# Score strips of 64 partitions, turned scores computed anew with the maxima as a product, and new orders

## The chip, the cores and the metric

One Trainium2 chip, 8 cores, the same program on each. A core takes two of the sixteen batches and exchanges nothing with the others. The metric is the device time in microseconds (us) of the slowest core, as the median over runs.

## What is computed

A decoder of two layers on x of shape (16, 112, 256), with a context of shape (16, 375, 256). Each of the six parts is added to x and reads x layer-normalized. The reference, cut:

```python
# layer 0, causal attention, one head of 64
w = softmax(einsum('bqh,bkh->bqk', q, k) / 8 + mask);  x += einsum('bqk,bkh->bqh', w, v) @ wo + bo
# layer 0, gated cross attention, 16 heads of 16; q from x; k, v from x; ka, va from the context
p  = softmax(einsum('bhqd,bhkd->bhqk', q, k) * 0.25)        # 112 own keys
pa = softmax(einsum('bhqd,bhkd->bhqk', q, ka) * 0.25)       # 375 context keys
gate = sigmoid(g)
x += merge((p @ v) * (1 - gate) + (pa @ va) * gate) @ Wo + bo
# layer 0, butterfly network: 256 -> 1024, ten stages of 2x2 weights, gelu, ten stages, 1024 -> 256
# layer 1, causal attention with rotary positions, 16 heads of 16, no biases
# layer 1, cross attention over the context, 16 heads of 16, q and k divided by their root mean square
scores = einsum('bqhd,bkhd->bhqk', rms(q), rms(k)) * 0.25;  x += einsum('bhqk,bkhd->bqhd', softmax(scores), v)
# layer 1, gated network of width 704 in which x, the hidden values and all weights are rounded to 4-bit floats
x += fp4(silu(fp4(x) @ fp4(w_gate).T) * (fp4(x) @ fp4(w_up).T)) @ fp4(w_down).T
```

The maximum that a softmax subtracts changes its result only by rounding.

## The kernel before

**Order.** Each engine has one list of calls, written out by hand: TensorE's from L648, ScalarE's from L1030, VectorE's from L1445, GpSimd's (L1674 to L1705) and SyncE's transfers (L1711: first, attn, ctx, xaux, xown, cross, up, down, fbias, rope, fp4). Semaphores tie the lists; an engine that waits holds everything behind it. PSUM has 8 banks: pairs of banks 0 to 3 for scores (`take_pair`, L278), banks 4 and 7 in turn for the rest (`take`, L271), banks 5 and 6 for the sums of batch 0 and 1. Arguments (b, ...) are the batch and then head groups or tiles.

**Layer 0's cross attention.** 16 heads of 16 lie as two halves m of 8 heads on 128 partitions. `x_queries` (L1234) spreads each half eight times, with all heads but one zeroed by `pmask`, so that a product over 128 partitions gives the scores of one head. `x_scores(b, g)` (L364) makes two heads at a time: queries on the 112 output partitions, 112 own and 375 context keys in the columns. VectorE takes the negative maxima over the keys (`x_maxima`, L1249), ScalarE the exponentials with the maxima as its bias and the sums as its accumulators (`x_exponentials`, L893), TensorE turns these probabilities 112 queries by 125 keys at a time (`x_turn`, L378), VectorE copies them out (`x_turned`, L1257), and `x_weighted` (L388) multiplies them with the values, in strips of 32 output columns, four strips of the array side by side. Then `factors` and `turn_factors` (L1269, L406) spread and turn the reciprocal sums with the gates, and `scale` (L1285) applies them.

**Layer 1's causal attention** has the same steps, with a mask product in bfloat16 ahead of the scores (`r_scores` L489, `r_maxima` L1358, `r_exponentials` L948, `r_turn_scores` L503, `r_scores_turned` L1365, `r_weighted` L510). **Layer 1's cross attention** takes no maxima, as its queries and keys are normalized: `c_scores` (L550) makes them turned at once, 125 keys by four heads of 112 queries, `c_exponentials` (L986) takes two tiles at a time into a ring of six in `PT`, `c_weighted` (L562) sums with a column of ones beside each value (`c_ones`, L1664), and `c_quotients` (L1304) divides.

**Weights folded on the way.** The butterfly's stages are multiplied into its matrices while the attention runs. GpSimd builds the low stages (`low`, L1607) of both sides and folds the three high stages of the down side (`fold_down`, L1631); VectorE folds the high stages of the up side (`fold_up`, L1322) in six calls and computes the block scales of the 4-bit weights (`m_scales` L1402, `m_powers` L1419), which GpSimd then rounds (`m_weights`, L1650). All of these read and write SBUF alone. Where the second batch begins, VectorE's list reads

```python
fold_up(1, 1)
x_maxima(1, 1)
x_turned(0, 7)
x_maxima(1, 2)
factors("x", 0)
x_turned(1, 0)
fold_up(2, 0)
x_turned(1, 1)
x_maxima(1, 3)
```

and in TensorE's list `x_turn(1, 1)`, `x_scores(1, 4)` and `x_turn(1, 2)` stand one behind the other.

Of the kernel before, what the change touches and what calls it, by code (L numbers as in the profile page):

```python
# [14 lines left out]
BF16 = mybir.dt.bfloat16  # L15
# [9 lines left out]
NK = TC // KT  # L25
KD = D // 128
H, HD = 16, 16
R, NU = 4, 4
NG = H // 2
# [22 lines left out]
    "base": (("ident", 128), ("pmask", 2 * R), ("causal", T),  # L52
# [34 lines left out]
class Banks:  # L87


    def __init__(self, s):  # L90
        self.s, self.uses, self.fills, self.use = s, {}, {}, {}

    def emptied(self, bank, name, fill=1):

        n = self.uses.get(bank, 0)
        self.uses[bank], self.fills[bank] = n + 1, self.fills.get(bank, 0) + fill
        self.use[name] = bank, self.fills[bank], n + 1
        return self.s(f"bank{bank}_read"), n
# [12 lines left out]

    def done(self, name):

        return self.s(f"bank{self.use[name][0]}_read"), self.use[name][2]
# [5 lines left out]
def build(nc, a, out):  # L120
    with ExitStack() as ctx:
# [4 lines left out]
        bk = Banks(s)  # L126
        PS = ctx.enter_context(nc.psum_tensor("PS", [128, 8, 512], F32))

        RING, SUMS = (4, 7), (5, 6)

        pack, col = {}, {}
        pk_first = sb("pk_first", [128, R * T])
        for name, parts in PACKS.items():
            width = sum(n for _, n in parts)
            pack[name] = pk_first[:, 0:width] if name == "first" else sb("pk_" + name, [128, width])
# [8 lines left out]
        ident, pmask, headsum = col["ident"], col["pmask"], col["headsum"]  # L144
# [15 lines left out]
        causalb = sb("causalb", [T, T], BF16)  # L160
# [5 lines left out]
        Q = sb("Q", [128, NB, NU, R, T])  # L166
        K = sb("K", [128, NB, KD, T + TC])
        c_K = sb("c_K", [128, NB, KD, TC])

        V = sb("V", [KT, NB, NK + 1, H, 32])  # L170

        negmax = sb("negmax", [T, NB, NU, R, 2])
        den = sb("den", [T, NB, 2, H])
        wide = sb("wide", [T, NB, 2, H, HD])
        wideT = sb("wideT", [128, NB, 2 * KD * T])
        part = sb("part", [128, 2 * KD * T])
        zeros = wideT[:, 0, 0:256].bitcast(BF16)

        P = sb("P", [T, R, (NK + 1) * KT])

        PT = sb("PT", [128, 2 * (NK + 1), R * T])
# [21 lines left out]
        P1 = PT[:].rearrange("p i t -> p (i t)")  # L203
# [10 lines left out]
        gu_end = KD * 2 * FF  # L214
        r_p = [pack["up"][0:T, gu_end + u * R * T:gu_end + (u + 1) * R * T] for u in range(NU - 1)] + [pk_first[0:T, 0:R * T]]
        r_pT = [pack["attn"][0:T, 0:R * T], pack["down"][0:T, NTD * D:NTD * D + R * T]]
# [12 lines left out]
        h_gate, h_prod = [[Q[0:T, b].rearrange("p u r t -> p (u r t)")[:, i * FF:(i + 1) * FF] for b in range(NB)] for i in range(2)]  # L229
# [13 lines left out]
        def own(ap):  # L243

            return ap.rearrange("p (g x) d -> p g (x d)", x=2).rearrange("p g (f d) -> p g f d", d=HD)[:, :, 0:4:3, :]

        def queries(b, m):

            return Q[:, b, 2 * m:2 * m + 2].rearrange("p u r t -> p (u r) t")

        def head(u, r):
            return 8 * (u // 2) + 2 * r + u % 2
# [15 lines left out]
        def tensor(pe):  # L268
            ring, pairs = [0], [0]

            def take(name):  # L271

                bank = RING[ring[0] % 2]
                ring[0] += 1
                pe.wait_ge(*bk.emptied(bank, name))
                return bank

            def take_pair(name):  # L278

                bank = 2 * (pairs[0] % 2)  # L280
                pairs[0] += 1
                pe.wait_ge(*bk.emptied(bank, name))
                return bank

            def spin(times, n):

                for _ in range(times):
                    pe.matmul(PS[:, SUMS[1], 0:n], zeros[:, 0:128], zeros[:, 0:n], start=True, stop=True)

            def turn_tokens(st, n, b):  # L290

                bank = take(f"{st}_tr{b}")
                pe.wait_ge(s("n_xn%d" % b), n + 1)
                for k in range(KD):
# [3 lines left out]
            def context_keys(st, w, b, m):  # L298
                bank = take(f"{st}_ck{b}{m}")
# [5 lines left out]
            def context_values(st, w, b, t):  # L305
                bank = take(f"{st}_va{b}{t}")
# [6 lines left out]
            def a_project(b):  # L313
                pe.wait_ge(*bk.done(f"a_tr{b}"))
                pe.wait_ge(*bk.emptied(2 + b, f"a_qk{b}"))
                for i in range(2):
                    for k in range(KD):
                        last = pe.matmul(PS[0:HS, 2 + b, i * T:(i + 1) * T], a_wqk[:, k, i * HS:(i + 1) * HS], xnT[:, k, tokens(b)],
                                         start=k == 0, stop=k == KD - 1)
                last.then_inc(*bk.full(f"a_qk{b}"))  # L320
                pe.wait_ge(*bk.emptied(b, f"a_v{b}"))
                for k in range(KD):
                    last = pe.matmul(PS[0:T, b, 0:HS], xnT[:, k, tokens(b)], a_wv[:, k, :], start=k == 0, stop=k == KD - 1)
                last.then_inc(*bk.full(f"a_v{b}"))

            def a_scores(b):
# [1534 lines left out]
```

## Time and profile before

| | |
|---|---|
| median of 3 runs | 246.31 us (244.86 to 247.08) |
| the profiled execution, from its first to its last instruction, slowest core | 245.0 us |
| TensorE busy, products | 206.5 us (84%), 1397 |
| TensorE busy, loading weights | 136.5 us (56%), beside the products |
| VectorE busy | 167.8 us (68%) |
| ScalarE busy | 115.4 us (47%) |
| GpSimd busy | 102.9 us (42%) |

Busy shares are means over stretches that have different limits. A group of products is written "out<-in, partitions in \* partitions out, partitions x columns, xcount"; on the other engines the tile written and the tiles read, with partitions x elements. "Idle before" is the time for which the engine stood just ahead of the row, with what ended it.

### The profile page before, as it was taken

How to read it: one execution, taken by the hardware profiler on the slowest of the kernel's cores; microseconds unless marked ns; L12 is line 12 of the kernel's file. 1: busy time of each engine (PE TensorE's matmuls, PEld its weight loads, DVE VectorE, ACT ScalarE, POOL GpSimd, SP SyncE). 2: the span in 40 equal slices, each digit the busy share in tenths (PEclk: the TensorE clock that was granted, in tenths of full speed). 3: DMA queues.
4: the chain of work that ended last, by engine and by line, in shares of the span. 5: the costliest groups of instructions: out<-in, count | busy, mean ns of one | idle time of the engine just before them, and what ended most of it. 6: DMA issues, size and time to landing. Idle time of an engine off the chain costs nothing.

```text
span 245.0 us, 3862 instructions; the slowest of 8 cores (241.8 to 245.0 us)
## 1 busy us (share of the span) xinstructions
PE 206.5 (84%) x1397; PEld 136.5 (56%) x1397; DVE 167.8 (68%) x318; ACT 115.4 (47%) x369; POOL 102.9 (42%) x72
## 2 busy tenths in 40 slices
PE   8779999929701999899999998979889999997665
PEld 2654765606401565567887865768545565654342
DVE  3113585899999889978767577768844417279970
ACT  3303328823550558746564653757446445642310
POOL 8200579999996003073972550004603400003720
PEclk9958999995985599999999999999999999999997
DMA  6999997000000000000000000000000000000000
GB/s 124 272 336 331 330 331 272 0 0 3 0 0 0 0 3 0 1 3 0 4 0 4 0 0 3 0 0 1 3 0 4 0 0 3 3 0 0 0 19 19
DMA packets 2258, 12.66 MB, mean 52 GB/s; under 512 B 256, under 2 KB 960, under 8 KB 1600
## 3 DMA queue, kind: packets, MB, share of 16 engines
q1 hardware_dynamic: 2096, 12.21, 15.8%
q8 instruction: 11, 0.18, 0.3%
q10 hardware_dynamic: 144, 0.21, 0.3%
q14 instruction: 7, 0.06, 0.1%
HBM read 12.19 MB, written 0.23 MB: 51 GB/s over the span
## 4 chain that ended last, share of the span: by engine, by line
PE 52%; DVE 31%; issue 5%; DMA 4%; ACT 3%; POOL 2%; SPq 1%; DVEq 0%
PE PS L558 8%; PE PS L375 8%; DVE pk_up L1327 5%; DMA pk_xaux<-xaux 4%; PE PS L308 4%; PE PS L385 4%; DVE m_sc L1413 3%; PE PS L499 3%; PE PS L401 2%; PE PS L301 2%; PE PS L572 2%; DVE negmax L1254 2%; DVE PT L1267 2%; PE PS L644 2%; DVE m_sc L1411 2%
## 5 line engine op out<-in xcount | busy, mean ns | idle before, releaser
L903 ACT ACTIVATE P<-PS,negmax 112x112 f32<-112x112 f32 x64 | 28.8, 464 | 24.2 <-DVE negmax L1254 21.7
L385 PE MATMUL PS<-pk_base,P 112*125 112x112 f32 x128 | 19.2, 296 | 17.9 <-DVE PT L1267 17.8
L1658 POOL TENSOR_TENSOR pk_xown<-pk_xown 128x704 f32<-128x704 f32 x6 | 10.1, 1676 | 55.2 <-DVE pk_xown L1424 55.2
L375 PE MATMUL PS<-K,Q 128*112 128x487 f32 x64 | 32.4, 633 | 0.2 <-DVE Q L1239 0.2
L385 PEld LDWEIGHTS PS<-pk_base,P 112*125 112x125 f32 x128 | 17.7, 205 | 24.1 <-DVE PT L1267 20.3
L1254 DVE TENSOR_REDUCE negmax<-PS 112x2 f32<-112x224 f32 (+1 forms) x32 | 19.7, 656 | 4.8 <-PE PS L375 4.8
L558 PE MATMUL PS<-Q,c_K 128*125 128x448 f32 x48 | 20.5, 553 | 0.0
L1267 DVE COPY PT<-PS 125x448 f32<-125x448 f32 x32 | 18.3, 614 | 0.8 <-PE PS L385 0.8
L1327 DVE SCALAR_TENSOR_TENSOR pk_up<-f_g,pk_up 128x257 f32<-128x257 f32 x16 | 17.1, 1126 | 0.0
L375 PEld LDWEIGHTS PS<-K,Q 128*112 128x112 f32 x64 | 11.3, 193 | 9.8 <-issue 8.9
L260 POOL TENSOR_TENSOR K<-K,V 112x352 f32<-112x352 f32 x3 | 2.7, 891 | 33.1 <-DVE V L1396 33.1
L992 ACT ACTIVATE PT<-PS 125x896 f32<-125x896 f32 x12 | 11.0, 915 | 8.7 <-PE PS L558 8.0
L903 ACT ACTIVATION_READ_ACCUMULATOR P<-PS,negmax 112x1 f32 x64 | 13.2, 206 | 0.0
L558 PEld LDWEIGHTS PS<-Q,c_K 128*125 128x125 f32 x48 | 8.3, 187 | 6.0 <-issue 5.7
L308 PE MATMUL PS<-pk_xaux,pk_ctx 128*125 128x256 f32 x24 | 8.4, 483 | 2.9 <-DMA pk_xaux<-xaux 2.8
L1660 POOL TENSOR_TENSOR pk_xown<-pk_xown 128x704 f32<-128x704 f32 x6 | 10.1, 1690 | 0.5
L1184 DVE TENSOR_SCALAR xn<-X,meanvar,rstd 112x256 f32<-112x256 f32 x12 | 6.2, 521 | 5.9 <-ACT rstd L856 5.8
L622 PE MATMUL PS<-pk_up,xnT 128*112 128x352 f32 x32 | 9.8, 459 | 0.0
L860 ACT ACTIVATE f_g<-PS 128x257 f32<-128x257 f32 (+1 forms) x12 | 5.5, 457 | 9.0 <-PE PS L431 5.1
L1656 POOL TENSOR_TENSOR pk_xown<-pk_fp,m_sc 128x704 f32<-128x704 f32 x6 | 8.4, 1393 | 3.2 <-DVE m_sc L1417 3.0
L854 ACT ACTIVATE logvar<-meanvar,eps 112x1 f32<-112x1 f32 x12 | 3.5, 295 | 12.7 <-DVE meanvar L1178 12.6
L957 ACT ACTIVATE pk_up<-PS,negmax 112x112 f32<-112x112 f32 x24 | 8.1, 358 | 2.2 <-DVE negmax L1362 2.2
(211 smaller groups left out, 495.4 us busy)
## 6 DMA issues: line engine op xcount, KB each, us to landing
pk_fp<-fp SPq DMA_DIRECT2D x1, 2112.0 KB, 35.1
pk_up<-up SPq DMA_DIRECT2D x1, 2084.0 KB, 22.2
pk_down<-down SPq DMA_DIRECT2D x1, 2072.0 KB, 28.5
pk_xown<-xown SPq DMA_DIRECT2D x1, 1282.0 KB, 14.6
pk_rope<-rope SPq DMA_DIRECT2D x1, 1024.0 KB, 30.2
pk_cross<-cross SPq DMA_DIRECT2D x1, 768.0 KB, 16.0
pk_ctx<-ctx SPq DMA_DIRECT2D x1, 750.0 KB, 8.8
pk_xaux<-xaux SPq DMA_DIRECT2D x1, 649.0 KB, 10.8
```

The source lines that it names most:

```text
L308: last = pe.matmul(PS[0:KT, bank, 0:D], ctxT[:, b, k, t * KT:(t + 1) * KT], w[:, k, :], start=k == 0, stop=k == KD - 1)
L375: last = pe.matmul(PS[0:T, bank + i, 0:T + TC], Q[:, b, u, 2 * half + i, :], K[:, b, u // 2, :], start=True, stop=True)
L385: last = pe.transpose(PS[0:KT, bank, t * T:(t + 1) * T], P[:, 2 * (g % 2) + i, t * KT:(t + 1) * KT], ident[0:T, 0:T])
L558: last = pe.matmul(PS[0:KT, bank + i, 0:R * T], c_K[:, b, u // 2, t * KT:(t + 1) * KT], Q[:, b, u].rearrange("p r t -> p (r t)"), start=Tr ...
L622: last = pe.matmul(PS[0:T, bank + gu, 0:FH], xnT[:, k, tokens(b)], m_wgu[:, k, gu * FF + h * FH:gu * FF + (h + 1) * FH], start=k == 0, sto ...
L903: last = act.activation(P[:, r, at:at + n], PS[0:T, bk.at(name) + i, lo:lo + n], ACT.Exp, bias=negmax[:, b, u, r, w:w + 1], accum_out=den[ ...
L992: act.activation(PT[0:KT, n % 6:n % 6 + 2, :], PS[0:KT, bk.at(name):bk.at(name) + 2, 0:R * T], ACT.Exp).then_inc(*bk.read(name))
L1254: last = v.tensor_reduce(negmax[:, b, u, 2 * half:2 * half + 2, w], PS[0:T, bank:bank + 2, lo:hi], AX.X, ALU.max, negate=True)
L1267: v.tensor_copy(tiles, PS[0:KT, bk.at(name), 0:(NK + 1) * T].rearrange("p (t q) -> p t q", q=T)).then_inc(*bk.read(name))
L1327: last = v.scalar_tensor_tensor(out=new[:, t, :], in0=old[:, t, :], scalar=f_highc[:, j, t, 0:1], in1=f_part[:, t, :], op0=ALU.mult, op1=A ...
L1658: gp.tensor_tensor(xr, xr, magic, ALU.add).then_inc(s("m_rounded"), 1)
L1660: gp.tensor_tensor(xr, xr, magic, ALU.subtract).then_inc(s("m_rounded"), 1)
```

## The change

1. The two batches' queries are spread four times and not eight. A head group is now a strip: heads 0 to 3 and 4 to 7 of a half lie on partitions 0 to 63 and 64 to 127, and each score product contracts over 64 partitions, two products of a pair addressing the two strips of the array.
2. The scores computed with queries on the output partitions now serve for the maxima alone. The maxima are turned by a product (`turn_maxima`), and VectorE makes of them `bias`, in bfloat16, as a coarse part and a remainder (`shifts`). A second product of keys and queries gives the scores turned (`x_turned_scores`, `r_turned_scores`), with the bias added in the same bank by a bfloat16 product with `select`. ScalarE takes the exponential of two banks at a time straight into the ring `PT` (`exponentials`), for all three attentions.
3. The sums come from a column of ones beside each value, in all three: `sums_out`, `turn_sums`, `quotients`, and, where an output matrix follows, `turn_values`. Gone are `x_turn`, `x_turned`, `x_exponentials`, `r_turn_scores`, `r_scores_turned`, `r_exponentials`, `turn_factors`, `factors`, `scale`, `c_gathered`, `c_output`, `c_quotients`, `c_ones` and two memsets.
4. Every bank is named in the order, and all orders are new.

```diff
+            def x_scores(b, m, r, bank):
...
+                for i in range(NS):
+                    last = pe.matmul(PS[0:T, bank + i, 0:T + TC], Q[strip(i), b, m, r, :], K[strip(i), b, m, :], start=True, stop=True)
...
-            def x_turn(b, g):
...
-                        last = pe.transpose(PS[0:KT, bank, t * T:(t + 1) * T], P[:, 2 * (g % 2) + i, t * KT:(t + 1) * KT], ident[0:T, 0:T])
...
+            def turn_maxima(st, b, bank):
...
+                for i in range(4):
+                    last = pe.matmul(PS[32 * i:32 * i + 32, bank, 0:T], negmax[:, b, i // 2, :], ident[0:T, 0:T], start=True, stop=True,
+                                     skip_group_check=True)
...
+            def x_turned_scores(b, m, t, bank):
...
+                for i in range(NS):
+                    pe.matmul(PS[0:n, bank + i, 0:R * T], select[strip(i), 2 * min(t, 1) + m, 0:n],
+                              bias[strip(i), b].rearrange("p r t -> p (r t)"), start=True, stop=False)
+                for i in range(NS):
+                    last = pe.matmul(PS[0:n, bank + i, 0:R * T], K[strip(i), b, m, at], Q[strip(i), b, m].rearrange("p r t -> p (r t)"),
+                                     start=False, stop=True)
...
+            def exponentials(st, b, m, t):
...
+                act.activation(PT[0:n, slot], PS[0:n, bk.at(name):bk.at(name) + NS, 0:R * T], ACT.Exp).then_inc(*bk.read(name))
...
+            def shifts(st, b):
...
+                v.tensor_copy(shiftb[:, b, :], turned_max).then_inc(s(f"{st}_shift{b}"), 1)
+                v.wait_ge(s(f"{st}_shift{b}"), 1)
+                v.scalar_tensor_tensor(out=shift[:, b, :], in0=shiftb[:, b, :], scalar=rest, in1=turned_max, op0=ALU.mult,
+                                       op1=ALU.add).then_inc(*bk.read(name))
+                v.wait_ge(*bk.done(name))
+                v.tensor_tensor(bias[:, b], bcast(shift[:, b, :], 1, R), bcast(pick, 2, T), ALU.mult).then_inc(s(f"{st}_bias{b}"), 1)
```

VectorE's and TensorE's new orders around the fold, and what changes for GpSimd and SyncE:

```diff
+            shifts("x", 0)
+            x_maxima(1, 1, 1)
+            x_maxima(1, 0, 1)
+            fold_up(0, 0)
+            x_maxima(1, 1, 2)
+            x_maxima(1, 0, 2)
+            x_maxima(1, 0, 3)
+            x_maxima(1, 0, 0)
+            x_maxima(1, 1, 0)
+            fold_up(0, 1)
+            x_maxima(1, 1, 3)
+            fold_up(1, 0)
+            context_values("c", 0, 1)
+            shifts("x", 1)
...
+            turn_maxima("x", 0, 6)
+            fold_up(2, 3)
+            x_scores(1, 0, 2, 4)
+            x_scores(1, 1, 1, 2)
+            x_scores(1, 0, 1, 6)
+            x_turned_scores(0, 1, 2, 0)
+            x_turned_scores(0, 1, 0, 2)
+            x_turned_scores(0, 1, 1, 0)
+            x_turned_scores(0, 0, 1, 6)
+            x_scores(1, 1, 2, 2)
+            x_turned_scores(0, 0, 0, 0)
+            x_scores(1, 1, 0, 6)
+            x_scores(1, 0, 3, 2)
...
-            for j in range(HIGH):
-                fold_down(j)
...
-            c_ones(0)
-            m_weights(0)
...
+            add_bias("x_xb", 1, 0, col["x_bo"], "ld_xown")
+            add_bias("x_xb", 1, 1, col["x_bo"], "ld_xown")
+            f_low(1)
...
+            down_bias()
+            d_low(6)
+            fold_down(0, 0)
...
+            f_add_bias(0)
+            m_weights(0, 0)
...
-            for name in ("first", "attn", "ctx", "xaux", "xown", "cross", "up", "down", "fbias", "rope", "fp4"):
+            for name in ("first", "attn", "ctx", "xaux", "xown", "up", "down", "fbias", "cross", "rope", "fp4"):
```

`turn_gate_up` moves from the last cross attention to the front of layer 1's causal attention, and most of the second cross attention's keys and values to between the parts of the first.

## Rows read from the trace of the kernel before

**Rows 1.** The table of cores: span and mean granted clock of TensorE.

```profile
core 4: 245.0 us, clock 0.937
```

**Rows 2.** Stretches: length, busy PE, PEld, DVE, ACT, POOL, clock, DMA share, GB/s.

```profile
32.90:78.80 45.90, 28.04 (x129) 16.77 (x127) 41.84 (x42) 21.31 (x77) 42.85 (x21) 0.84 0.19 66
78.80:129.00 50.20, 48.50 (x435) 34.21 (x435) 42.17 (x85) 30.47 (x106) 20.04 (x14) 0.94 0.01 1
129.00:183.50 54.50, 49.78 (x338) 36.95 (x335) 39.57 (x75) 29.36 (x109) 14.96 (x11) 1.00 0.00 1
183.50:213.40 29.90, 29.78 (x280) 17.05 (x278) 11.46 (x30) 16.40 (x27) 4.75 (x3) 1.00 0.01 2
213.40:245.00 31.60, 21.94 (x90) 13.32 (x88) 21.48 (x53) 7.66 (x19) 8.01 (x9) 0.95 0.03 7
```

**Rows 3.** Timeline from 44 us, three engines: start, length, engine, line, operation, shapes.

```profile
48.09 4.51 POOL L1648 TENSOR_TENSOR d_w<-d_w,pk_down 128x2048 f32<-128x2048 f32 x1
48.77 3.87 DVE L1413 TENSOR_SCALAR m_sc<-m_sc 128x44 f32<-128x44 f32 x1
...
57.80 11.22 DVE L1327 SCALAR_TENSOR_TENSOR pk_up<-f_g,pk_up 128x257 f32<-128x257 f32 x4
...
72.57 4.50 POOL L1648 TENSOR_TENSOR d_w<-d_w,pk_down 128x2048 f32<-128x2048 f32 x1
...
78.84 2.02 PE L385 MATMUL PS<-pk_base,P 112*125 112x112 f32 x8 [12.66 <-DVE PT L1267]
...
81.88 1.67 DVE L1327 SCALAR_TENSOR_TENSOR f_g<-pk_up 128x257 f32<-128x257 f32 x4
```

**Rows 4.** TensorE's groups by line and shape: count, busy, mean ns, idle before.

```profile
L558 PE MATMUL PS<-Q,c_K 128*125 128x448 f32 x48 | 20.5, 553 | 0.0
...
L499 PE MATMUL PS<-K,Q 128*112 128x112 f32 x64 | 7.6, 261 | 0.0
```

**Rows 5.** Timeline of TensorE from 80 us: start, length, line, operation, shapes.

```profile
80.65 3.46 PE L375 MATMUL PS<-K,Q 128*112 128x487 f32 x4
...
85.26 1.13 PE L385 MATMUL PS<-pk_base,P 112*125 112x112 f32 x8
86.32 0.97 PE L401 MATMUL PS<-PT,V 125*32 125x112 f32 x32
87.22 1.89 PE L375 MATMUL PS<-K,Q 128*112 128x487 f32 x4
88.95 1.03 PE L385 MATMUL PS<-pk_base,P 112*125 112x112 f32 x8
89.81 1.80 PE L375 MATMUL PS<-K,Q 128*112 128x487 f32 x4
91.45 1.02 PE L385 MATMUL PS<-pk_base,P 112*125 112x112 f32 x8
```

**Rows 6.** ScalarE's and VectorE's groups by line and shape, same columns as rows 4.

```profile
L903 ACT ACTIVATE P<-PS,negmax 112x375 f32<-112x375 f32 x32 | 18.4, 574 | 0.0
L903 ACT ACTIVATION_READ_ACCUMULATOR P<-PS,negmax 112x1 f32 x64 | 13.2, 206 | 0.0
L903 ACT ACTIVATE P<-PS,negmax 112x112 f32<-112x112 f32 x32 | 11.3, 354 | 24.2 <-DVE negmax L1254 21.7 <-PE PS L385 2.6
L992 ACT ACTIVATE PT<-PS 125x896 f32<-125x896 f32 x12 | 11.0, 915 | 8.7 <-PE PS L558 8.0 <-PE PS L572 0.6
...
L1267 DVE COPY PT<-PS 125x448 f32<-125x448 f32 x32 | 18.3, 614 | 0.8 <-PE PS L385 0.8
...
L1239 DVE SCALAR_TENSOR_TENSOR Q<-PS,pk_xown,pk_base 128x896 f32<-128x896 f32 x4 | 4.4, 1142 | 0.0
```

**Rows 7.** Timeline of TensorE from 0 and of GpSimd from 30 us, same columns.

```profile
13.86 2.07 PE L308 MATMUL PS<-pk_xaux,pk_ctx 128*125 128x256 f32 x4 [2.84 <-DMA pk_xaux<-xaux]
...
35.26 0.25 POOL L1622 TENSOR_TENSOR d_lowA<-pk_down 128x32 f32<-128x32 f32 x1 [1.14 <-DMA pk_down<-down]
...
40.69 3.75 POOL L1645 TENSOR_TENSOR pk_down<-pk_down 128x1024 f32<-128x1024 f32 x2
```

**Rows 8.** The chain that ended last, its last stretch: start, length, what.

```profile
237.76 4.47 PE PS L644 x12
```

More of the change, by code:

```diff
@@ L360, in x_project, with x_values @@
+            def x_values(b, bank):
+                pe.wait_ge(s("ld_xown"), 16)
+                pe.wait_ge(*bk.done(f"x_tr{b}"))
+                take(f"x_v{b}", bank)
                 for k in range(KD):
@@ L362, in x_project @@
                 last.then_inc(*bk.full(f"x_v{b}"))
-            def x_scores(b, g):
-                u, half = g // 2, g % 2
-                if b == 0 and g < NB:
-                    pe.wait_ge(*bk.done(f"x_q{g}"))
-                    pe.wait_ge(*bk.done(f"x_k{g}"))
-                if g % 4 == 0:
-                    pe.wait_ge(*bk.done(f"x_ck{b}{u // 2}"))
-                bank = take_pair(f"x_d{b}{g}")
-                for i in range(2):
-                    last = pe.matmul(PS[0:T, bank + i, 0:T + TC], Q[:, b, u, 2 * half + i, :], K[:, b, u // 2, :], start=True, stop=True)
-                last.then_inc(*bk.full(f"x_d{b}{g}"))
@@ new lines, in x_turned_scores @@
+            def x_turned_scores(b, m, t, bank):
+                name, (at, n) = f"x_s{b}{m}{t}", keys(t)
+                pe.wait_ge(s(f"x_bias{b}"), 1)
+                take(name, bank, 2)
+                for i in range(NS):
[4 more added lines that the diff above has]
+                                     start=False, stop=True)
+                last.then_inc(*bk.full(name))
@@ new lines, in turn_sums @@
+            def turn_sums(st, b, bank):
+                n = 2 if st == "x" else 1
+                for w in range(n):
+                    pe.wait_ge(*bk.done(f"{st}_pv{b}{1 if st == 'c' else w}"))
+                take(f"{st}_ts{b}", bank, n)
+                for w in range(n):
+                    for i in range(KD * NS):
+                        last = pe.transpose(PS[0:T, bank + w, i * 128:(i + 1) * 128], sums[:, b, w, i * T:(i + 1) * T], ident)
+                last.then_inc(*bk.full(f"{st}_ts{b}"))
@@ new lines, in turn_values, with output @@
+            def turn_values(st, b, bank):
+                pe.wait_ge(*((s(f"x_vals{b}"), 1) if st == "x" else bk.done(f"r_ts{b}")))
+                take(f"{st}_vt{b}", bank)
+                for k in range(KD):
+                    last = pe.transpose(PS[:, bank, k * T:(k + 1) * T], vals[:, b, 0].rearrange("p h d -> p (h d)")[:, k * 128:(k + 1) * 128],
+                                        ident[0:T, 0:T])
+                last.then_inc(*bk.full(f"{st}_vt{b}"))
+            def output(st, b, w, bank):
+                pe.wait_ge(*bk.done(f"{st}_vt{b}"))
+                take(f"{st}_o{b}", bank)
@@ L475, in r_project, with r_values @@
                 last.then_inc(*bk.full(f"r_qk{b}"))
-                bank = take(f"r_v{b}")
+            def r_values(b, bank):
+                pe.wait_ge(s("ld_rope"), 16)
+                pe.wait_ge(*bk.done(f"r_tr{b}"))
+                take(f"r_v{b}", bank)
                 for k in range(KD):
@@ L596, in turn_down, with c_scores @@
-            def turn_down(j):
-                bank = take(f"m_wd{j}")
+            def c_scores(b, m, t, bank):
+                pe.wait_ge(s(f"c_q{b}"), m + 1)
+                pe.wait_ge(*bk.done(f"c_ck{b}{m}"))
+                take(f"c_s{b}{m}{t}", bank, 2)
+                for i in range(NS):
+                    last = pe.matmul(PS[0:KT, bank + i, 0:R * T], K[strip(i), b, m, keys(t)[0]], Q[strip(i), b, m].rearrange("p r t -> p (r t)"),
+                                     start=True, stop=True)
+                last.then_inc(*bk.full(f"c_s{b}{m}{t}"))
```

1679 lines of the change are left out of this document (826 added, 853 removed).

## The prediction

> **What bounds the kernel now.** The table of cores comes first: core 4 is the slowest, 245.0 us [rows 1]; the median of the runs shown is 246.31, so 1.3 us lie around the span, and the sum below is made against the span. The table of stretches [rows 2] shows TensorE busy for nearly all of every stretch from 78.8 to 213.4, and two exceptions. From 32.9 to 78.8 it is busy 28.0 of 45.9 us, while VectorE is busy 41.8 and GpSimd 42.9; from 213.4 on it waits for a chain of VectorE steps. The timeline [rows 3] says what the first exception is: GpSimd folds weights with operations of 1.9 to 4.6 us, one behind the other, until 77.1. A VectorE operation on 44 numbers that reads only SBUF starts 0.7 us after such an operation and ends with it, 3.87 us later; four products of fold_up take 11.22 us, and 1.67 once GpSimd is idle. So a VectorE operation whose inputs all lie in SBUF ends no sooner than the GpSimd operation in progress, while copies out of PSUM do not suffer. TensorE then waits 12.66 us for a VectorE copy of turned probabilities.
>
> The Trainium skill (SBUF — State Buffer, "SBUF: two separate sides") calls this an exclusive lock on a shared port pair, taken by a VectorE operation with two SBUF inputs or in a two-port mode; the trace agrees, with 3.87 us for 44 numbers, and the sum stays the same.
>
> **The change part by part.** TensorE first. A float32 product is two instructions, each of 0.84 ns per column: four score instructions of 487 columns go from start to start in 1.64 us [rows 5].
> - *Score strips.* Before, 16 steps of 4 such instructions take 16 x 1.64 = 26.2 us. After, each pair is two products on 64 partitions each, in two halves of the array. No row shows two halves side by side. Nearest are the weighted sums, in four strips of 32 output columns: 32 instructions of 112 columns, 94 ns alone, in 0.90 us [rows 5], which is four at once. Bounds: a pair costs one product (0.82) or two (1.64). I take one, by that row: 13.1 us, saving 13.1. The second cross attention's 48 instructions of 448 columns [rows 4] fall likewise from 48 x 0.373 = 17.9 to 9.0, and the causal scores from 64 x 0.094 + 8 x 0.19 = 7.5 to 4.5 (the eight are bfloat16 mask products, which keep their price).
> - *Turned probabilities.* 128 transposes go (16 x 0.86 = 13.8 us, [rows 5]) with 32 VectorE copies (18.3 us, [rows 6]). In their place stand 16 turned score pairs: 448 columns twice (0.75) plus a bfloat16 product of 448 columns at half the price, 0.19; 16 x 0.93 = 14.9. In the causal layer 4 x 1.31 = 5.3 (two mask products more) stand for 3.5 of transposes.
> - *Exponentials.* ScalarE was busy 18.4 + 11.3 = 29.7 us with the two forms of L903, beside reading 64 accumulators; now 16 steps at the price of L992, 0.915 [rows 6], take 14.6. VectorE is out of the loop scores, exponential, weighted sum.
> - *Added:* per batch and layer a product that turns the maxima (0.2), three VectorE steps (copy, combine, spread: 0.25 + 0.25 + 0.57, half of L1239's 1.14 for half its elements, [rows 6]), sums copied out (0.6), turned (0.44 to 0.88), divided (0.7 to 1.7) and values turned back. The query spreading is halved, 12 x 0.55 saved. The negative maxima themselves cost the same.
> - *Changes of strip form.* Full, 64-row and 32-column instructions alternate. In [rows 5] 32 narrow instructions need 0.90 and not 0.76, and the full group ahead of and behind them 0.10 more each: 0.34 for two changes. I count 44 changes before and 71 after: 0.17 each, +4.6 us.
>
> The Trainium skill (TensorEngine Tiling (Array Packing), "Key Properties") says that a change of tiling mode drains TensorE; the rows agree, at 0.17 us. The page TensorE: Matmul & The Clock Gate, "Measured speedup vs the span model", gives 3.07 times for four row tiles; an estimate by its efficiency for two strips, 1.53 times, would put the sum near 227, a rival below.
>
> **The sum, by landmarks.**
> 1. *First cross scores.* The wait for the context weights until 13.8 [rows 7] stays. But both causal score products now lie ahead of it, the second batch's normalization no longer trails behind the first, half the query spreading gates the start, and one projection is moved behind: 30.0, not 32.9.
> 2. *Second batch's maxima turned.* GpSimd's up-fold waits now for both normalizations of the layer (about 25.7), its weights landing earlier, as the 0.75 MB pack is behind them. It ends near 31.5; the down pack lands 2.3 us sooner than the 35.2 of [rows 7], and the fold of 36.4 us (40.7 to 77.1, [rows 3, 7]) begins 1.8 us sooner and ends near 75.2. (One more addition now stands in the down chain.) VectorE meets it three times. The bias product of batch 0 (due 46.4) waits up to 4.5 us. fold_up(0,0) then needs four ends of GpSimd operations, until about 65; x_maxima(1,1,2) stands behind it, and TensorE at x_scores(1,0,3) behind that, idle some 8.6 us. fold_up(0,1) stands ahead of x_maxima(1,1,3) and passes only after 75.2, so that the maxima are done at 77.6 and turned at 78.2. Work upstream can't move this point; batch 0 is wholly scored and weighted by then, which before it is only in part.
> 3. *Last weighted sum of cross attention.* Left: 8 turned pairs 7.5, 9 weighted groups 3.4, keys, values and squares of the next cross attention 6.3, down-fold 3.4, up-turns 1.8, turns and output 2.1: 24.5; 14 changes of form 2.5; waits at fold_up(2,*) 2.7. 78.2 + 29.7 = 107.9. Before: 129.0.
> 4. *First scores of the last attention.* Expansion and contraction 12.8, remaining keys and values 6.4, projections 5.1, gate and up weights turned (moved here) 2.7, causal scores 4.5 and 5.3, weighted 1.5, the rest 8.7: 47.0. 27 changes 4.6. Waits where a batch's chain maxima, shift, exponential, sums, quotients, values has no cover: 7.2. 58.8 in all, 166.7; before 54.5 us (129.0 to 183.5), with less in it.
> 5. *Last context sum.* 12 pairs 9.0, weighted 4.5, the rest 2.2, changes 2.0, waits 1.2: 18.9 against 29.9 [rows 2]. ScalarE's load (12 x 0.915 and 5 others, 16 us) lies just under it. 185.6.
> 6. *Tail.* VectorE's chain is the same; the last half's down product alone remains behind it, 6 of the 12 instructions of 4.47 us [rows 8], partly covered by a ScalarE copy: 1.1 less; one gather is off, 0.3. 30.2 against 31.6: 215.8.
>
> With 1.3 around it: **217 us**.
>
> **Rivals.**
> - *Half overlap.* If the pairs run only 1.5 times as fast as alone, their 43.7 us (13.1 + 14.9 + 9.0 + 6.7) become 58.2; some 4 hide in the waits: 227. For it: two halves write 128 rows each to PSUM, which the narrow strips don't. Against it: four narrow strips lose nothing. 0.12.
> - *Slower.* The halves run one after another: + 43.7, of which 12 hide in waits, 249; and each pair then pays a change of form between its halves, 64 x 0.17 = 11, at most 260. Middle 254. It decides only when the overlap is all but absent. 0.05.
> - *The clock.* In the causal layer TensorE has 26 us of work in some 33, with waits of 1 to 2 us. Behind the 12.66 us of idling the trace has four score instructions in 3.46 us and not 1.80 [rows 3, 5]: 1.2 against 2.4 GHz. In the granted clock the stretch from 129.0 reads 1.00, with waits below 1.5 us. If 8 us of work run at the lower level: 225. 0.11.
> - *No block.* If the fold_up products don't meet GpSimd (the maxima of batch 1 come through by 68), landmarks 2 to 6 move 10 us: 207. Against it stand all four products of [rows 3]. 0.08.
> - *My forecast,* 209 to 222: 0.64.
>
> The range takes all but the serial case and the outer halves of the others: 206 to 229. Faster by over 1% (about what a measurement of this kernel can tell from no change) 0.92, within 1% 0.03, slower 0.05.
>
> **What the new profile would show.** Score instructions of 64 partitions starting in twos a few ns apart; if the second starts 0.4 us later, landmark 1's pairs and all of 3 to 5 are wrong. 32 exponentials over 896 columns at 0.92. A product of the fold of over 2 us, ending with a GpSimd operation, and TensorE idle 6 to 10 us ahead of 67. GpSimd's fold ending at 75. First context scores near 167, last output 216. Wrong would be: a chain that leaves TensorE idle over 12 us in landmark 4, or a stall where a bank is read late by VectorE in the last attention.

## The result, and the profile after

The changed kernel takes 222.6 us (median of 6 runs, 221.5 to 231.9); the kernel before took 246.1 beside it. The ratio is 0.901, 95% interval 0.896 to 0.907. In some executions two or four cores run some 15 us longer at a lower clock from early on; such cores, and in the ratios such executions, are left out below, and the others are called undisturbed. The forecast was 217, range 206 to 229.

The table of cores of the profiled execution (221.94 us) answers to [rows 1]:

```profile
core 0: 214.8 us, clock 0.960
core 1: 220.1 us, clock 0.920
core 2: 219.4 us, clock 0.927
```

Before, all cores ended within 3.2 us of each other, near one clock. Now there are two groups. In the three undisturbed runs 9 of 24 cores end at 218.9 to 220.1 and 15 at 214.2 to 216.5, and the slowest core sets the time. The table of stretches of core 1, cut at the landmarks of the prediction, answers to [rows 2] (columns as there):

```profile
0.00:29.52 29.52, 25.85 (x113) 15.68 (x113) 10.85 (x37) 10.16 (x32) 8.65 (x15) 0.94 0.91 283
29.52:72.81 43.29, 35.26 (x277) 18.86 (x277) 37.19 (x51) 17.05 (x34) 42.50 (x20) 0.95 0.26 92
72.81:104.23 31.42, 30.93 (x273) 20.13 (x273) 20.81 (x43) 19.92 (x38) 5.62 (x4) 0.90 0.00 1
104.23:163.51 59.28, 54.33 (x407) 37.65 (x407) 42.65 (x80) 28.10 (x64) 35.89 (x24) 1.00 0.01 2
163.51:182.34 18.83, 18.52 (x262) 10.95 (x262) 7.42 (x21) 13.59 (x22) 0.00 (x0) 1.00 0.01 2
182.34:220.10 37.76, 26.10 (x80) 15.29 (x80) 21.74 (x51) 7.28 (x17) 8.00 (x9) 0.71 0.02 7
```

| landmark | forecast | core 1 | its step: forecast | measured |
|---|---|---|---|---|
| first cross scores | 30.0 | 29.5 | 30.0 | 29.5 |
| second batch's maxima turned | 78.2 | 73.2 | 48.2 | 43.7 |
| last weighted sum of cross attention | 107.9 | 104.2 | 29.7 | 31.0 |
| first scores of the last attention | 166.7 | 163.5 | 58.8 | 59.3 |
| last context sum | 185.6 | 182.3 | 18.9 | 18.8 |
| end | 215.8 | 220.1 | 30.2 | 37.8 |

The middle came nearly as worked out. Two steps did not: the second is 4.5 us short, the last 7.6 long. The timeline around the first one (three engines, as [rows 3]):

```profile
47.32 2.08 DVE L1317 TENSOR_TENSOR bias<-shift,pk_base 128x448 bf16<-128x448 f32 x1
48.99 6.04 POOL L1660 TENSOR_TENSOR pk_down<-d_w,pk_down 128x1024 f32<-128x1024 f32 x2
51.61 1.67 DVE L1347 SCALAR_TENSOR_TENSOR pk_up<-f_g,pk_up 128x257 f32<-128x257 f32 x4
...
60.74 10.57 DVE L1347 SCALAR_TENSOR_TENSOR pk_up<-f_g,pk_up 128x257 f32<-128x257 f32 x4
63.27 4.01 POOL L1660 TENSOR_TENSOR pk_down<-pk_down 128x1024 f32<-128x1024 f32 x2
67.24 3.78 POOL L1664 TENSOR_TENSOR d_w<-pk_down 128x2048 f32<-128x2048 f32 x1
71.10 4.60 POOL L1667 TENSOR_TENSOR d_w<-d_w,pk_down 128x2048 f32<-128x2048 f32 x1
...
72.81 0.60 PE L393 MATMUL PS<-pk_base,negmax 112*32 112x112 f32 x8 [6.96 <-DVE negmax L1304]
```

The bias product, at 47.32, was held up: it took 2.08 us, and 0.62 at 78.09, with GpSimd idle from 75.7. fold_up(0, 0), at 51.61, was not held up at all: GpSimd was, its two operations taking 6.04 us and not the 4.0 of the same pair at 63.27. fold_up(0, 1), at 60.74, was held up as in [rows 3], and TensorE waited 6.96 us behind it. GpSimd's fold ended at 75.7 (forecast 75.2).

The timeline of TensorE in the last network, first core 1, then core 0:

```profile
200.78 1.35 PE L640 MATMUL PS<-pk_base,V 112*128 112x112 f32 x6 [4.58 <-DVE pk_down L1450]
202.86 5.70 PE L653 MATMUL PS<-pk_down,d_lowA 128*112 128x256 f32 x12 [0.72 <-ACT d_lowA L1056]
208.49 0.63 PE L640 MATMUL PS<-pk_base,V 112*128 112x112 f32 x2
209.74 2.02 PE L653 MATMUL PS<-pk_down,d_lowA 128*112 128x256 f32 x4 [0.62 <-ACT d_lowA L1056]
211.55 0.95 PE L640 MATMUL PS<-pk_base,V 112*128 112x112 f32 x4
213.36 4.00 PE L653 MATMUL PS<-pk_down,d_lowA 128*112 128x256 f32 x8 [0.85 <-ACT d_lowA L1059]
```

```profile
199.23 1.27 PE L640 MATMUL PS<-pk_base,V 112*128 112x112 f32 x6 [4.58 <-DVE pk_down L1450]
201.22 5.39 PE L653 MATMUL PS<-pk_down,d_lowA 128*112 128x256 f32 x12 [0.72 <-ACT d_lowA L1056]
...
209.90 2.13 PE L653 MATMUL PS<-pk_down,d_lowA 128*112 128x256 f32 x8 [0.85 <-ACT d_lowA L1059]
```

Both cores wait 4.58 us ahead of L640, and then run their 12 down products at half the clock. Core 0 has the full clock back by the last 8 products (2.13 us), core 1 never gets it back (4.00 us). Granted clock, core 1, then core 0:

```profile
200.00:205.00 5.00, 3.50 (x11) 2.70 (x12) 4.73 (x10) 0.83 (x3) 2.39 (x3) 0.50 0.02 5
205.00:210.00 5.00, 4.38 (x11) 2.25 (x10) 1.04 (x3) 0.36 (x1) 0.00 (x0) 0.50 0.02 5
```

```profile
200.00:205.00 5.00, 4.28 (x12) 3.02 (x11) 3.86 (x8) 0.83 (x3) 1.20 (x2) 0.50 0.02 3
205.00:210.00 5.00, 3.53 (x15) 1.90 (x15) 0.42 (x1) 0.95 (x3) 0.00 (x0) 0.88 0.08 23
```

0.50 is 1.2 GHz, 1.00 is 2.4. From the last context sum to the end core 0 takes 34.0 us, core 1 37.7.

### The profile page after: what moved, and what is told of

Its sections match the earlier page's. It is cut to its first block, busy times and chain, and to the rows that moved or that the text cites. A ratio compares the mean times of both kernels' runs of the same rounds, so it can differ in the third digit from the quotient of the medians.

```text
span 220.1 us, 3802 instructions; the slowest of 8 cores (214.8 to 220.1 us)
## 1 busy us (share of the span) xinstructions
PE 191.0 (87%) x1406; PEld 118.6 (54%) x1406; DVE 140.7 (64%) x279; ACT 96.1 (44%) x205; POOL 100.6 (46%) x69
## 4 chain that ended last, share of the span: by engine, by line
PE 65%; DVE 24%; ACT 6%; issue 4%; ACTq 0%; DVEq 0%
DVE pk_up L1347 7%; PE PS L308 6%; PE PS L299 5%; PE PS L653 5%; PE PS L588 5%; PE PS L382 5%; PE PS L406 3%; PE PS L490 3%; PE PS L502 3%; PE PS L282 2%; DVE negmax L1304 2%; ACT PT L940 2%; PE PS L430 2%; PE PS L443 2%; PE PS L458 2%
## 5 line engine op out<-in xcount | busy, mean ns | idle before, releaser
L940 ACT ACTIVATE PT<-PS 125x896 f32<-125x896 f32 (+1 forms) x32 | 28.6, 913 | 15.7 <-PE PS L406 8.0
L430 PE MATMUL PS<-PT,V 125*32 125x112 f32 (+1 forms) x512 | 16.2, 266 | 1.1 <-ACT PT L940 1.0
L430 PEld LDWEIGHTS PS<-PT,V 125*32 125x32 f32 (+1 forms) x512 | 12.1, 111 | 7.7 <-issue 4.6
L382 PE MATMUL PS<-K,Q 64*112 64x487 f32 x64 | 15.4, 587 | 0.0
L406 PE MATMUL PS<-Q,K 64*125 64x448 f32 (+1 forms) x64 | 14.9, 536 | 0.0
L653 PE MATMUL PS<-pk_down,d_lowA 128*112 128x256 f32 (+1 forms) x24 | 11.7, 657 | 2.2 <-ACT d_lowA L1056 1.3
L588 PE MATMUL PS<-Q,K 64*125 64x448 f32 x48 | 10.4, 557 | 0.0
L653 PEld LDWEIGHTS PS<-pk_down,d_lowA 128*112 128x112 f32 (+1 forms) x24 | 6.5, 298 | 6.2 <-issue 2.6
L1667 POOL TENSOR_TENSOR d_w<-d_w,pk_down 128x2048 f32<-128x2048 f32 x2 | 9.1, 4565 | 0.2
L382 PEld LDWEIGHTS PS<-K,Q 64*112 64x112 f32 x64 | 5.3, 171 | 6.3 <-issue 4.5
```

Source lines behind the costliest of these rows:

```text
L382: last = pe.matmul(PS[0:T, bank + i, 0:T + TC], Q[strip(i), b, m, r, :], K[strip(i), b, m, :], start=True, stop=True)
L406: last = pe.matmul(PS[0:n, bank + i, 0:R * T], K[strip(i), b, m, at], Q[strip(i), b, m].rearrange("p r t -> p (r t)"), start=False, stop=True)
L430: last = pe.matmul(PS[32 * r:32 * r + 32, bank, (m * NS + i) * T:(m * NS + i + 1) * T], V[0:n, b, t, head(m, i, r), :], PT[0:n, slot, i, r ...
L588: last = pe.matmul(PS[0:KT, bank + i, 0:R * T], K[strip(i), b, m, keys(t)[0]], Q[strip(i), b, m].rearrange("p r t -> p (r t)"), start=True ...
L653: last = pe.matmul(PS[0:T, bank, 0:D], hqT[b][0:n, t, :], m_wdT[0:n, t, :], start=t == 0, stop=t == NTD - 1)
L940: act.activation(PT[0:n, slot], PS[0:n, bk.at(name):bk.at(name) + NS, 0:R * T], ACT.Exp).then_inc(*bk.read(name))
```

## The experiments

Each is an edit of the changed kernel. Twelve ran.

### The strips: do two halves of the array work side by side?

Run serialc:

```diff
-                    last = pe.matmul(PS[0:KT, bank + i, 0:R * T], K[strip(i), b, m, keys(t)[0]], Q[strip(i), b, m].rearrange("p r t -> p (r t)"),
+                    last = pe.matmul(PS[0:KT, bank + i, 0:R * T], K[strip(0), b, m, keys(t)[0]], Q[strip(0), b, m].rearrange("p r t -> p (r t)"),
```

> The changed kernel with both score products of each pair of the last cross attention on the same 64 partitions (the first strip), so that they can't run side by side; the output is not the reference's. Theory 1 (the prediction's: a pair costs one product of 0.75 us because the two strips run side by side): each of 12 pairs takes 1.5 us, the stretch from the first context scores to the last context sum takes 27 to 28 us and not 18.8, a core ends 8 to 9 us later. Theory 2 (the strips share the array only in part, and the gain is elsewhere): less than 5 us.

The stretch from the first context scores to the last context sum (table of stretches), its first four pairs, and the same four in the changed kernel (timelines of TensorE):

```profile
162.18:189.98 27.80, 27.50 (x262) 15.21 (x262) 8.43 (x23) 14.25 (x22) 0.00 (x0) 1.00 0.00 1
```

```profile
162.18 6.28 PE L588 MATMUL PS<-Q,K 64*125 64x448 f32 x16
```

```profile
163.51 3.27 PE L588 MATMUL PS<-Q,K 64*125 64x448 f32 x16
```

27.80 on every core, against 18.83: 8.97 us for 12 pairs, 0.747 each, one product's price. With both products on one strip four pairs take 6.20 from start to the next instruction, with two strips 3.21: two strips are 1.93 times as fast, and not 1.5 times as in the half-overlap rival. The ratio to the kernel before is 0.936 (0.932 to 0.939). The half-overlap rival and the slower one fall: the overlap is whole.

The Trainium skill (TensorEngine Tiling (Array Packing), "Key Properties") says that tiles work independently of each other; the runs agree, with 0.747 us for the second product of a pair once it has to wait for the first and nothing while it has its own strip.

### What a change of strip form costs

Run forms, with the same product ahead of each weighted sum; these stand in banks whose sums are open, and the values of the run are not the reference's:

```diff
                 take(f"c_s{b}{m}{t}", bank, 2)
+                pe.matmul(PS[:, bank, 480:496], zeros[:, 0:128], zeros[:, 0:16], start=True, stop=True, skip_group_check=True)
```

> The changed kernel with one bfloat16 product of 16 columns on the whole array, whose result nobody reads, ahead of each of the 24 calls of c_scores and weighted in the last cross attention. Each stands between instructions on 64 partitions or 32 columns, so it adds about two changes of strip form. Theory 1 (the prediction's 0.17 us for a change): 24 x 0.34 = 8 us, less for the few that stand where the form changes anyway, so the stretch from the first context scores to the last context sum grows from 18.8 to 25 to 27 us and the cores end 6 to 8 us later. Theory 2 (a change is nearly free, and the 0.10 to 0.15 us behind each group in the rows is how the end of a group is drawn): 1 to 2 us.

```profile
163.64:186.60 22.96, 22.96 (x286) 12.16 (x285) 8.43 (x23) 14.13 (x22) 0.00 (x0) 1.00 0.01 1
```

22.96 against 18.83: 4.1 us and neither of the two amounts expected. Start to start, a pair with its extra product takes 1.06 and without one 0.75, so two changes cost 0.31 at most; a weighted tile goes from about 0.43 to 0.64, two changes 0.21. Following the order, the 24 products add 35 changes: 0.12 us each, the product itself included. The forecast had 0.17. This is a mean: by the two differences a change is at most about 0.15 us for the 64-row form and 0.10 for the 32-column form. The ratio to the kernel before is 0.905 (0.900 to 0.911), beside 0.901, though the median undisturbed core ends at 219.6 and not 216.0: in the two undisturbed executions no core ends above 220.6, so none has the long end of core 1 above on top of its 4 us.

### The block between GpSimd and VectorE

Run nofold cuts GpSimd's second and third fold stage (`fold_down` with j of 1 and 2) to 8 numbers an operation; one of its three edited lines, the other two being alike:

```diff
-                    gp.tensor_tensor(new[:], old[:], weight(0), ALU.mult).then_inc(s("d_folded"), 1)
+                    gp.tensor_tensor(*((new[:], old[:], weight(0)) if j == 0 else (new[:, 0:1, 0:8], old[:, 0:1, 0:8], old[:, 0:1, 0:8])), ALU.mult).then_inc(s("d_folded"), 1)
```

> The changed kernel with the second and third stage of GpSimd's fold of the down weights cut to 8 numbers each, so that GpSimd is free from 49 us on and the output is not the reference's. Theory 1 (GpSimd's operations in progress make VectorE's four products of fold_up(0, 1) take 10.57 us and with them TensorE wait 6.96): the products take 1.67 us, the wait goes, the second batch's maxima are turned near 66, the cores end 6 to 8 us sooner (207 to 209 undisturbed). Theory 2 (another limit stands close behind, VectorE's or ScalarE's load up to 104): the wait goes but less than 4 us come through.

```profile
61.60 1.66 DVE L1347 SCALAR_TENSOR_TENSOR pk_up<-f_g,pk_up 128x257 f32<-128x257 f32 x4
```

```profile
66.51 0.39 PE L393 MATMUL PS<-pk_base,negmax 112*32 112x112 f32 x8
66.71 0.57 PE L430 MATMUL PS<-PT,V 125*32 125x112 f32 x16
```

As theory 1 has it: 1.66 us, no wait, maxima turned at 66.5, undisturbed cores mostly at 205 to 207 with the tail's second group at 208 to 210. Median 211.9, ratio 0.860 (0.856 to 0.864). From the first cross scores (26.8 on this core) to the last weighted sum of the cross attention (94.9) it takes 68.2 us where the changed kernel takes 74.7: 6.5 us come through, of a wait of 6.96 and of what the lower clock behind it costs (3 us, below).

Run meet moves fold_up(0, 0):

```diff
-            fold_up(0, 0)
             x_maxima(1, 1, 2)
             x_maxima(1, 0, 2)
+            fold_up(0, 0)
```

> The changed kernel with fold_up(0, 0) behind two more maxima of the second batch, so that it begins near 56 and not at 51.6. Theory 1 (the prediction's: four products of the fold, each ending no sooner than the GpSimd operation in progress): they take 8 to 11 us in place of 1.67, until about 66, the other maxima come behind, TensorE waits some 5 to 8 us more, median 226 to 230. Theory 2 (the 1.67 us show that the products pass when all operands are ready, wherever they stand): they take 1.67 again and the time stays at 222.

Both theories missed, in an instructive way. On seven cores the products took 1.67 us at the new place too, on one 11.00. Timeline of core 0, then of core 2:

```profile
56.34 6.41 POOL L1667 TENSOR_TENSOR pk_down<-pk_down 128x2048 f32<-128x2048 f32 x1
56.71 1.67 DVE L1347 SCALAR_TENSOR_TENSOR pk_up<-f_g,pk_up 128x257 f32<-128x257 f32 x4
```

```profile
55.76 4.50 POOL L1667 TENSOR_TENSOR pk_down<-pk_down 128x2048 f32<-128x2048 f32 x1
57.38 11.00 DVE L1347 SCALAR_TENSOR_TENSOR pk_up<-f_g,pk_up 128x257 f32<-128x257 f32 x4
...
71.31 1.72 PE L430 MATMUL PS<-PT,V 112*32 112x112 f32 x32 [12.63 <-ACT PT L940]
```

Same program, same chip; VectorE arrives 0.37 us after the start of GpSimd's operation and passes four products in a row, while GpSimd's operation grows from 4.50 to 6.41; or it arrives 1.62 us after, and waits. Core 2 ends at 221.4, the seven others at 212.9 to 218.1. On core 0, where VectorE passes, TensorE waits 3.30 and 1.84 us instead of once 6.96, and turns the maxima at the full clock (0.40 us, not 0.60). In two of the four executions no core ends above 217, and the time is 218.6 and 218.8: the ratio of 0.889 (0.885 to 0.893) is of these two. In the two others one core ends at 221.4 or 222.2, and the time is 223.3 and 224.1, so that the median of the four, 221.0, is hardly better than the changed kernel's.

The Trainium skill (SBUF — State Buffer, "Terms") has the loser of the shared port pair wait in full and the pair held for the whole instruction. The rows of both cores agree as to the waiting: 1.91 us more for GpSimd on core 0, about the 1.67 of VectorE's products; 11.00 for VectorE on core 2. As the records have it, though, GpSimd's operation had started 0.37 us before the four products that passed on core 0; whether it held the pair by then, no row shows.

Runs late and late2 leave the work whole and move VectorE's fold_up(0, 1) and fold_up(1, 0) behind the steps for which TensorE waits; late2 also has two steps of the next attention ahead of VectorE's fold_up(1, 1). ScalarE's fold_up(1, 1) stands behind the sums in late, and behind the key norms in late2. Late2's edit, ScalarE first, then VectorE:

```diff
-            fold_up(1, 1)
             sums_out("x", 0, 0)
...
             c_key_norms(0, 1)
+            fold_up(1, 1)
...
-            fold_up(0, 1)
             x_maxima(1, 1, 3)
-            fold_up(1, 0)
...
             c_keys(0, 0)
+            fold_up(0, 1)
+            fold_up(1, 0)
+            context_values("c", 0, 2)
+            c_keys(0, 1)
             fold_up(1, 1)
...
-            context_values("c", 0, 2)
-            c_keys(0, 1)
```

> The changed kernel with fold_up(0, 1) and fold_up(1, 0) behind the second batch's last maxima, its shift and the first batch's quotients on VectorE, and ScalarE's fold_up(1, 1) behind the sums. Theory 1 (what stands between 65.9 and 72.8 is VectorE held up by GpSimd in fold_up(0, 1)): TensorE's wait of 6.96 us goes, the maxima are turned near 66, and the last weighted sum of the cross attention comes 4 to 7 us sooner than 104.2; the end moves as much: median near 217. Theory 2 (VectorE's load until 101 is the bound, and the folds only wait at another place): the wait comes back ahead of the quotients or of turn_up, gain below 2 us.

> As the run late, but ScalarE's fold_up(1, 1), which held its squares of the keys until 79 there (TensorE waited 8.56 us for them), stands behind the first key norms, and VectorE's fold_up(0, 1) and fold_up(1, 0) behind the first c_keys. Theory 1 (VectorE held up by GpSimd is all that keeps TensorE from running on at 66): no wait of TensorE above 3 us between 60 and 90, last weighted sum of the cross attention 4 to 6 us sooner than 104.2, core spans 210 to 213 where the changed kernel has 214.8. Theory 2 (the folds cost VectorE the same wherever they stand, and turn_up or the squares wait instead): gain below 2 us on a core.

In late the maxima are turned at 65.1 to 67.2 on the eight cores, but the wait comes back 14 us later, longer. TensorE, core 7:

```profile
65.97 0.38 PE L393 MATMUL PS<-pk_base,negmax 112*32 112x112 f32 x8
...
79.76 1.62 PE L565 MATMUL PS<-c_scr,pk_base 128*128 128x375 f32 x2 [8.56 <-ACT c_scr L1004]
```

ScalarE's list held its fold_up(1, 1), which needs VectorE's fold_up(0, 1), ahead of the squares. Its one undisturbed run has 221.2, cores at 215.9 to 219.3: no gain, as theory 2 has it. Late2 takes that link away (core 3):

```profile
66.44 0.39 PE L393 MATMUL PS<-pk_base,negmax 112*32 112x112 f32 x8
...
71.51 0.79 PE L565 MATMUL PS<-c_scr,pk_base 128*128 128x375 f32 x2
...
76.58 0.41 PE L450 MATMUL PS<-pk_base,vals 112*128 112x112 f32 x2 [0.43 <-DVE vals L1338]
...
81.03 1.09 PE L458 MATMUL PS<-pk_xown,oT 128*112 128x256 f32 x4 [1.13 <-ACT oT L891]
```

No wait above 1.13 us, the last weighted sum ends at 96.5 and not 104.2, the median is 213.2, ratio 0.866 (0.861 to 0.871). From the first cross scores that is 67.2 us against 74.7; the 7.5 are more than the wait of 6.96, because the clock does not fall either. Behind its wait, the changed kernel needs 9.6 us from the turned maxima (72.81) to the next turned scores (82.44), late2 6.7 for the same instructions (66.44 to 73.09), and TensorE is busy throughout in both. The changed kernel's stretch (core 1) and late2's (core 3), clock third from the end (8 of late2's 58 products began before it):

```profile
72.81:82.44 9.63, 9.63 (x50) 6.83 (x50) 7.40 (x12) 2.39 (x6) 2.89 (x1) 0.68 0.00 0
```

```profile
66.44:73.09 6.65, 6.65 (x58) 4.65 (x51) 4.63 (x7) 1.75 (x5) 6.57 (x3) 1.00 0.00 0
```

Some of the two gains, 6.96 and 3.0, goes to new short waits further on.

Run syncold puts `"cross"` ahead of `"up"` in SyncE's list again.

> The changed kernel with the 768 KB of cross ahead of up and down again in SyncE's list. Theory 1 (the prediction's: GpSimd's fold starts when its weights have landed, and VectorE's fold_up(0, 1) passes with one of its operations): up and down land 2.3 us later, GpSimd's folds and the turned maxima of the second batch come 1.5 to 2 us later, and so does the end. Theory 2 (GpSimd has slack, as it waits for the second normalization and not for up): under 0.5 us, no measurable change.

On core 3 GpSimd waits 1.76 us for up, the maxima are turned at 74.2 to 75.3 on the eight cores (72.2 to 73.1 without the edit), and the median core span over all executions is 217.4 against 216.0. The mechanism shows: the maxima come some 2 us later (forecast 1.5 to 2), the ends of the cores 1.4. In the ratio, 0.906 (0.900 to 0.912) against 0.901, the two intervals overlap, so the time by itself can't tell it.

### The last network: order and clock

Run tail has the old order of batch 0's halves, in TensorE's list

```diff
-            m_product(0, 1, 6)
             m_product(0, 0, 0)
+            m_product(0, 1, 6)
...
-            m_turn_hidden(0, 1, 6)
-            m_turn_hidden(0, 0, 7)
-            m_down(0, 0, 7)
-            m_down(0, 1, 0)
+            m_turn_hidden(0, 0, 0)
+            m_down(0, 0, 1)
+            m_turn_hidden(0, 1, 6)
+            m_down(0, 1, 1)
```

and likewise in the three others; the banks of the last products (the third argument) change with it. Run spin leaves the order and fills the wait:

```diff
             m_product(1, 1, 6)
+            spin(18, 512, 4)
             m_turn_hidden(0, 1, 6)
```

> The changed kernel with the halves of batch 0 in the old order in the last network: (0, 0) ahead of (0, 1) in all four lists, and turned and multiplied one by one. Theory 1 (the new order makes TensorE wait 4.58 us until both halves are rounded, and the granted clock falls to 0.50 behind that wait): the wait is split, products of the first half run in it, the clock stays above 0.9 until VectorE's last rounding, and the time from that rounding to the end is the 8.0 us of before and not 10.7 (core 0) or more (core 1): every core ends near 212 to 213, the median near 215. Theory 2 (the tail is long for another reason, the order is free): the median stays at 222, with cores at 219 to 220 in most runs.

> The changed kernel with 18 bfloat16 products of 512 columns, whose results nobody reads, ahead of the turning of the hidden values; nothing else is changed. Theory 1 (the lower clock is what costs): the clock stays near 1.00 from 200 us on, the 12 down products take 3.3 us and not 5.4 to 5.7, cores end between 212 and 214, the median near 215. If the order of the halves alone costs and the clock does not, the end stays at 214.8 to 220 and the median at 222.

In spin all 22 undisturbed cores end at 211.8 to 214.1: the group at 219 to 220 is gone. Its one undisturbed run has 215.8. TensorE on core 1:

```profile
196.43 4.05 PE L282 MATMUL PS<-bias 128*128 128x512 bf16 x18
201.17 0.77 PE L640 MATMUL PS<-pk_base,V 112*128 112x112 f32 x6 [0.70 <-DVE pk_down L1451]
202.85 3.00 PE L653 MATMUL PS<-pk_down,d_lowA 128*112 128x256 f32 x12 [0.91 <-ACT d_lowA L1057]
...
209.13 2.13 PE L653 MATMUL PS<-pk_down,d_lowA 128*112 128x256 f32 x8 [0.85 <-ACT d_lowA L1060]
```

The 12 down products take 3.00 us in place of 5.39 to 5.70, and the last network 31.3 us on every core in place of 33.8 to 34.0 or 37.4 to 37.7. The clock is shown as the cause: nothing else was changed. Tail splits the wait, but the clock still falls about where it waits 1.50 us (8 down products in 3.3 to 3.8 us, 2.1 at the full clock); 15 of its 26 undisturbed cores end at 210.4 to 212.8 and 11 at 215.0 to 216.7. Theory 1 was half right: less is lost than before, the clock does not stay up.

### Both mended

Late2tail and late2spin join the edits of late2 with those of tail or spin; late2both is late2tail with 18 extra products in two of its waits, 12 and 6.

> The run late2 with the halves of batch 0 in the last network as in the run tail. If both mend separate waits (VectorE held up by GpSimd at 60 to 72; the wait of 4.58 us for both halves ahead of the down product), the gains add: cores at full clock 204 to 205 where late2 has 207 to 208, median 209 to 210. If one needs the other's slack: no gain over late2's 213.2.

> The run late2 with 18 bfloat16 products of 512 columns ahead of the turning of the hidden values, as in the run spin. If the lower clock behind the 4.58 us of waiting is what spreads the cores (207 to 212 in late2): all cores within 205 to 207, median 208.5 to 209.5, clock 1.00 from 190 us on. If not: 213 as in late2.

> The run late2tail with 18 bfloat16 products of 256 columns in the two waits between the first down product and the second, to hold the clock there. Expected if waits and clock are both understood: cores within 203.5 to 205.5, median 207 to 208, the last down product of 8 instructions 2.1 us on every core. Otherwise no better than late2tail.

| run | median, us | ratio to before |
|---|---|---|
| changed kernel | 222.6 | 0.901 (0.896 to 0.907) |
| late2 | 213.2 | 0.866 (0.861 to 0.871) |
| late2tail | 211.1 | 0.860 (0.856 to 0.864) |
| late2spin | 208.9 | 0.852 (0.848 to 0.855) |
| late2both | 207.2 | 0.844 (0.841 to 0.848) |

The gains add: the extra products take 2.8 us off the median undisturbed core of the changed kernel (216.0 to 213.2), and 3.1 off that of late2 (208.8 to 205.7). In late2spin all 32 cores end within 204.5 to 207.3, and the profiled slowest shows the clock at nine tenths or more in every slice but the third and fourth:

```profile
PEclk9976999999999999999999999999999999999999
```

Late2tail gained 2.1 us where 3 to 4 were expected: six of the eight profiled cores lose the clock again, their last network taking 33.1 to 34.4 us and not 30.6. Late2both has the median that was expected, but on one of its eight profiled cores the last 8 down products take 3.77 us and not 2.1. Its extra products write to the bank in which the first down sum of batch 0 is open, and its values are not the reference's (that the one causes the other was not tried), so it stands as an experiment only. The fastest complete kernel of the study is late2spin.

## Why the prediction was right or wrong

**What bounds the kernel, and the strips:** right. A pair costs one product (0.747 us in serialc), and the last attention's scores and sums took 18.8 us against 18.9. That this is so close is in part luck: the sum has 1.2 us of waits, and TensorE was idle for 0.3.

**Turned probabilities and exponentials:** right. The turned pair starts every 0.95 us (forecast 0.93), the exponential of two banks takes 0.913 (0.915), and VectorE is out of the loop. The page of the changed kernel:

```profile
L940 ACT ACTIVATE PT<-PS 125x896 f32<-125x896 f32 (+1 forms) x32 | 28.6, 913 | 15.7 <-PE PS L406 8.0
```

**Changes of strip form:** a term mis-sized. 0.17 us each, as read from [rows 5], measured at most 0.12 on average; the 41 changes of landmarks 3 and 4 are 7.1 us in the sum and would be 4.9.

**Landmark 2:** "fold_up(0,0) then needs four ends of GpSimd operations, until about 65" is the step that failed. It took 1.67 us: VectorE came 0.49 us after the start of a GpSimd operation and passed all the same; why it could stays open (last section). With it went the pause of 8.6 us ahead of 67. The second claim, "fold_up(0,1) ... passes only after 75.2", missed too: three of its products had gone with earlier operations, and the fourth passed at 71.3 with the operation that ended then. The pause that came, 6.96 us, is behind fold_up(0, 1); that it lies within the 6 to 10 us foreseen ahead of 67 is chance. That the block with GpSimd holds the second batch's maxima was right, shown by nofold and late2.

**Landmark 3:** 31.0 against 29.7. The sum left out the clock behind the pause, 9.6 us in place of 6.7 at its start, and its other terms were together too dear by about half as much.

**Tail:** "VectorE's chain is the same; the last half's down product alone remains behind it" failed. VectorE's chain did stay the same (21.15 us from the residual sum to the last rounding on core 0, 21.16 before), but TensorE was no longer on time for its end: it first waits for both halves of batch 0 (4.58 us), and then does 12 down products at 1.2 GHz while batch 1 waits. At the full clock the tail takes 31.3 us (spin), 1.1 above the forecast; the clock adds 2.7 us on most cores and 6.4 on about a third, and the slowest of eight is nearly always one of those.

**The rivals:** "the clock" was placed in the causal layer, where the stretch reads 1.00 throughout, and came at two other places, each with a wait of over 4 us. It can come there too: on core 6 of late2 the granted clock is 0.50 from 146.0 to 149.4, in the causal layer, and the same work takes 1.6 us longer than on core 7. "No block" would have given 207; nofold has 211.9, with a median core at 206.8 and the tail's second group at 208 to 210. The two misses, 4.5 us short and 7.6 long, cancel in part, which is luck; so the time lies 5 to 6 us above the forecast, just outside the 209 to 222 given to the forecast itself and within the range.

## What to carry to other kernels

Price a wait of TensorE by what stands behind it as well: here the lower clock added 3 us to a wait of 7.0 and 3 to 6 to one of 4.6, and 18 products that nobody reads bought 4 us back (late2 to late2spin). A VectorE operation with all operands in SBUF beside long GpSimd operations should stand where nobody waits for it, on every list: moving it on VectorE alone (late) only moved the wait to ScalarE's list. Of eight cores the slowest counts, so an effect that hits a third of them sets the time.

## What was not expected of the hardware

VectorE's products pass GpSimd's fold at 0.37 and 0.49 us after the start of its operation (1.67 us for four, GpSimd's longer by 1.9 to 2.0 us), and VectorE's operations are held at 0.68 [rows 3] and at 1.62 (core 2 of meet). It is not delay alone: in the changed kernel itself a product that comes 0.13 us after GpSimd's start, at 63.40, is held for 2.12, there directly behind another product that had been held. But a product can be held without a held one ahead of it, too. In the kernel before, on the core of [rows 3], a first product of fold_up comes 0.34 us after GpSimd's start, directly behind a copy out of PSUM, and is held for 1.33 us, with GpSimd's operation no longer than usual:

```profile
94.47 1.39 POOL L1656 TENSOR_TENSOR pk_xown<-pk_fp,m_sc 128x704 f32<-128x704 f32 x1
94.81 1.33 DVE L1327 SCALAR_TENSOR_TENSOR pk_up<-f_g,pk_up 128x257 f32<-128x257 f32 x1
```

So arriving within half a microsecond is no rule for passing. What decides between the two engines then was not tried and stays open.

With the same program and the same wait of 4.58 us, the clock came back some 7 us after its fall on most cores (between 199.2 and 200, and between 206 and 207, on core 0) and not by the end, over 15 us later, on others. Which cores differs from run to run; what decides it stays open as well.
